# Expert results weighted inside the loop and summed in memory by an adding scatter

## The diff under test

Each finished row is multiplied on VectorE by its gate weight inside the loop. The weights come by two more indirect gathers per tile, of the 8 probabilities of each pair's token, from an array in device memory that is stored there in the first turn. The scatter adds its rows into one array of token rows (`compute_op=ALU.add`), which is set to zero at the start, 4.25 MB with its dummy rows. The end reads this array in eight groups of 512 tokens and takes their maxima. The calculation of the probabilities and of the rows' targets moves ahead, and the selection of each pair's two weights is dropped.

```diff
@@ -45,7 +45,7 @@
     FULL = 2 * T // TW
     NT = FULL + 2 * (E - 2)
     NU = 2 * NT
-    DUMMY = 2 * T
+    DUMMY = T
     CW = C * E
     SB = T // NB
     assert C * 2 == NB and SB * 2 == P and HK == 2 and MK == 4
@@ -57,7 +57,8 @@
         def sem(name):
             return ctx.enter_context(nc.semaphore(name))
 
-        pair_rows = nc.dram_tensor("pair_rows", [2 * T + 2 * P, H], F32, kind="Internal").ap()
+        sum_rows = nc.dram_tensor("sum_rows", [T + 2 * P, H], F32, kind="Internal").ap()
+        prob_rows = nc.dram_tensor("prob_rows", [T, E], F32, kind="Internal").ap()
 
 
 
...
@@ -94,8 +95,8 @@
             words = slots[2][:, n * HALF:(n + 1) * HALF].bitcast(F16)
             onehot_r.append(words[:, 0:P * HC].rearrange("p (c r two) -> p c r two", r=P, two=2))
             onehot_t.append(words[:, P * HC:].rearrange("p (c t two) -> p c t two", t=NU, two=2))
-        y_low = slot_words(2, C * H)
-        y_high = stage[:, 0:C * H]
+        zeros = slots[2][:, SLOT - CH:SLOT]
+        y_sum = slot_words(2, C * H)
         x_res = x_tok
 
 
...
@@ -349,6 +345,10 @@
             load_expert(0, 0)
             sp.wait_ge(expert_in[0], 16)
             sp.sem_inc(raw_ready, FILL)
+            sp.wait_ge(zeros_set, 1)
+            sp.dma_start(sum_rows[0:T, :].rearrange("(p r) h -> p (r h)", p=P).rearrange("p (b z) -> p b z", z=CH),
+                         zeros.unsqueeze(1).to_broadcast([P, C * H // CH, CH])).then_inc(zeroed, 16)
+            sp.dma_start(sum_rows[T:T + 2 * P, :].rearrange("(p r) h -> p (r h)", p=P), zeros[:, 0:2 * H]).then_inc(zeroed, 16)
             sp.wait_ge(gateT_turned, NX)
             sp.wait_ge(chunks_done, EC)
             sp.dma_start(ring[:, SLOT:2 * SLOT].bitcast(F32), ring[:, 0:SLOT].bitcast(F32)).then_inc(side_copied, 16)
@@ -378,15 +378,11 @@
 
 
 
-            wait_scatters(0)
-            for n in range(4):
-                sp.dma_start(quarter(y_low, n), token_rows(pair_rows, 0, n)).then_inc(low_in[n], 16)
-                sp.wait_ge(low_in[n], 16)
-
-            sp.wait_ge(chunks_done, FILL * E)
-            for n in range(4):
-                wait_scatters(2 + n if n < 3 else 1)
-                sp.dma_start(quarter(y_high, n), token_rows(pair_rows, T, n)).then_inc(high_in[n], 16)
+            for g in range(NG):
+                wait_scatters(g)
+                sp.dma_start(group_of(y_sum, g).rearrange("p (c h) -> p c h", c=CG),
+                             sum_rows[g * CG * P:(g + 1) * CG * P, :].rearrange("(c p) h -> p c h", p=P)
+                             ).then_inc(sum_in[g], 16)
 
...
@@ -443,6 +439,7 @@
             step(count(dummy_no[:, :].rearrange("p (a b) -> p a b", b=2), [[0, NU // 2], [P, 2]],
                        base=DUMMY - T // 2, mult=1))
             pool.sem_inc(consts_ready, 1)
+            nc.gpsimd.memset(zeros, 0.0).then_inc(zeros_set, 1)
 
...
@@ -494,8 +492,20 @@
                     pool.wait_ge(put_set, 2 * i + 2)
                     pool.sem_inc(dma_go, 1)
                     nc.gpsimd.indirect_dma_start(
-                        pair_rows, bass.IndirectOffsetOnAxis(ap=put_now[h][:, 0:1].bitcast(U32), axis=0),
-                        y[h][:, :], None).then_inc(scattered[h], 16)
+                        sum_rows, bass.IndirectOffsetOnAxis(ap=put_now[h][:, 0:1].bitcast(U32), axis=0),
+                        y[h][:, :], None, compute_op=ALU.add).then_inc(scattered[h], 16)
+
+            def gather_weights(tile, n):
+                i = tile + n
+                for h in range(2):
+                    nc.gpsimd.tensor_copy(weight_now[h][:, :], weight_row[:, bass.ds(2 * i + h, 1)]).then_inc(weight_set, 1)
+                for h in range(2):
+                    pool.wait_ge(weight_set, 2 * i + 2)
+                    pool.sem_inc(dma_go, 1)
+                    nc.gpsimd.indirect_dma_start(
+                        weights_in[h][:, :], None, prob_rows,
+                        bass.IndirectOffsetOnAxis(ap=weight_now[h][:, 0:1].bitcast(U32), axis=0)
+                    ).then_inc(weighted[h], 16)
 
             def add_bias(tile, n):
                 part = x_res[:, bass.ds((tile + n) * H, H)]
@@ -512,18 +522,17 @@
                     gather(tile, n + 2)
                 if n < FULL:
                     add_bias(tile, n)
-                if isinstance(tile, int) and n == 1:
+                if isinstance(tile, int) and n == 0:
                     pool.wait_ge(put_ready, 1)
+                    pool.wait_ge(prob_stored, 16)
+                    pool.wait_ge(zeroed, 32)
                 if later(tile, n, 1):
                     scatter(tile, n - 1)
+                if not last:
+                    gather_weights(tile, n)
 
             turns(pool, turn)
 
-
-            pool.wait_ge(low_scaled, 4)
-            pool.wait_ge(high_scaled, 1)
-            last = slice(3 * QC * H, C * H)
-            nc.gpsimd.tensor_tensor(y_high[:, last], y_high[:, last], y_low[:, last], ALU.add).then_inc(high_summed, 1)
 
         @block.scalar
         def _(act):
...
@@ -583,6 +592,8 @@
                 act.wait_ge(distances, n - 1)
                 nc.scalar.activation(onehot_r[n], onehot_r[n], ACT.Relu, scale=-1.0, bias=one_e[:, 0:1]
                                      ).then_inc(rows_high, 1)
+            act.wait_ge(logits_ready, 1)
+            nc.scalar.activation(prob[:, :], prob[:, :], ACT.Exp).then_inc(exp_done, 1)
 
             def expert(tile, n):
                 if isinstance(tile, int) and n < 2:
@@ -605,8 +616,8 @@
 
                 i = tile + n
                 if isinstance(tile, int) and n == 0:
-                    act.wait_ge(logits_ready, 1)
-                    nc.scalar.activation(prob[:, :], prob[:, :], ACT.Exp).then_inc(exp_done, 1)
+                    act.wait_ge(prob_ready, 1)
+                    act.dma_start(prob_rows.rearrange("(p c) e -> p (c e)", p=P), prob[:, :]).then_inc(prob_stored, 16)
                     return
                 done = act.value_load(pace_i[0:1, bass.ds(i, 1)], min_val=EC, max_val=FILL * E)
                 goal = act.value_load(pace_i[0:1, bass.ds(i + 1, 1)], min_val=EC, max_val=FILL * E)
@@ -635,20 +646,6 @@
             turns(act, turn)
 
 
-            for n in range(4):
-                act.wait_ge(low_in[n], 16)
-                for c in range(n * QC, (n + 1) * QC):
-                    part = y_low[:, c * H:(c + 1) * H]
-                    last = nc.scalar.activation(part, part, ACT.Copy, scale=pair_w[:, 0, c:c + 1])
-                last.then_inc(low_scaled, 1)
-
-            act.wait_ge(high_in[3], 16)
-            for c in range(3 * QC, C):
-                part = y_high[:, c * H:(c + 1) * H]
-                last = nc.scalar.activation(part, part, ACT.Copy, scale=pair_w[:, 1, c:c + 1])
-            last.then_inc(high_scaled, 1)
-
-
             for g in range(NG):
                 act.wait_ge(qT_done, g + 1)
...
@@ -877,24 +867,21 @@
 
             def results_rows():
 
-                V.tensor_scalar(tab_k[:, :], p_table[1][:, 0:NU], 0.0, float(T), ALU.not_equal, ALU.mult)
-                step(V.scalar_tensor_tensor(tab_v[:, :], tab[:, :], 0.0, dummy_no[:, :], ALU.is_equal, ALU.mult))
-                step(V.tensor_tensor(tab_v[:, :], tab_v[:, :], tab_k[:, :], ALU.add))
-                V.scalar_tensor_tensor(put_row[:, :], tab_x[:, :], T / 2 - 1.0, tab_v[:, :], ALU.add, ALU.add
-                                       ).then_inc(put_ready, 1)
-
-            def weights_of_pairs(part):
-
-                if part == 0:
-                    dve.wait_ge(exp_done, 1)
-                    step(V.tensor_reduce(top[:, :], by_ce(prob[:, :]), AX.X, ALU.add))
-                    step(V.reciprocal(top[:, :], top[:, :]))
-                    step(V.tensor_tensor(by_ce(prob[:, :]), by_ce(prob[:, :]), over_e(top[:, :]), ALU.mult))
-                elif part == 1:
-                    pick(pair_w[:, 0, :], is_first, prob, is_first)
-                elif part == 2:
-                    pick(pair_w[:, 1, :], is_second, prob, is_second)
-
+                V.tensor_scalar(tab[:, :], tab[:, :], 0.0, None, ALU.is_equal)
+                step(V.tensor_scalar(tab_f[:, :], tab_x[:, :], T / 2 - 1.0, None, ALU.add))
+                V.tensor_tensor(tab_v[:, :], tab[:, :], dummy_no[:, :], ALU.mult)
+                step(V.tensor_scalar(tab_c[:, :], tab_f[:, :], 1.0 / P, 0.5 / P - 0.5, ALU.mult, ALU.add))
+                V.tensor_tensor(put_row[:, :], tab_f[:, :], tab_v[:, :], ALU.add)
+                step(V.tensor_scalar(tab_c[:, :], tab_c[:, :], MAGIC, MAGIC, ALU.add, ALU.subtract))
+                V.tensor_scalar(tab_x[:, :], tab_f[:, :], float(C), None, ALU.mult)
+                step(V.tensor_scalar(tab_c[:, :], tab_c[:, :], -float(C * P - 1), None, ALU.mult))
+                V.tensor_tensor(weight_row[:, :], tab_x[:, :], tab_c[:, :], ALU.add).then_inc(put_ready, 1)
+
+            def probabilities():
+                dve.wait_ge(exp_done, 1)
```

(76 more changed lines are left out.)

## The program it belongs to

```python
gate_w = softmax(rms_norm(x) @ wg_W + wg_b + (cond @ gg_W + gg_b))
topk_w, topk_i = top_k(gate_w, 2)
cw = sum(one_hot(topk_i, E) * topk_w[..., None], axis=-2)
h1 = relu(einsum('bsh,ehm->bsem', x, W1) + b1)
h2 = relu(einsum('bsem,emn->bsen', h1, W2) + b2)
out_e = einsum('bsen,enh->bseh', h2, W3) + b3
s = einsum('bseh,bse->bsh', out_e, cw)
# the FFN behind it: s is quantized by one scale for the whole array
i_scale = max(abs(s)) / 127.0
q = clip(round(s / i_scale), -128, 127)
out = x + (einsum('bsk,ok->bso', q, q_weight) * w_scale * i_scale + bias)
```

## Where the time went without the edit

| what | value |
|---|---|
| time, median of 3 | 543.56 us |
| profiled execution: its own time, span | 544.54 us, 542.6 us |
| TensorE matmul busy | 484.9 us (89%) |
| VectorE busy | 314.5 us (58%) |
| ScalarE busy | 308.9 us (57%) |
| GpSimd busy | 207.4 us (38%) |
| read from, written to device memory | 44.78 MB, 13.37 MB |
| scatters (70) issue to landing, min, median, max | 2.4, 2.5, 5.9 us |
| mean granted clock | 0.941 |

### One profiled run, no edit

One profiled execution on the slowest core, in us unless ns is written; L12 is line 12 of the kernel. 1 busy time (PEld: TensorE's weight loads), 2 busy tenths in 40 slices (PEclk: granted clock), 3 DMA queues, 4 the chain that ended last, 5 costly groups with the idle time before them and its releaser, 6 DMA issues.

```text
span 542.6 us, 13017 instructions
## 1 busy us (share of the span) xinstructions
PE 484.9 (89%) x3905; PEld 457.8 (84%) x3906; DVE 314.5 (58%) x488; ACT 308.9 (57%) x592; POOL 207.4 (38%) x351
## 2 busy tenths in 40 slices
PE   7938599999999999999999999999999999984364
PEld 2217499999999999999999999999999999983353
DVE  4698555476436744764377443853774763344876
ACT  5735564475457744854577446844874754448332
POOL 5000424445434445444344454533444443331300
PEclk9968599999999999999999999999999999996568
DMA  8579518215111231151112311151111157442218
GB/s 276 223 249 305 184 39 316 66 49 198 44 48 39 75 157 48 48 193 58 39 39 77 155 54 43 48 203 39 39 39 45 52 150 238 138 118 95 77 39 272
DMA packets 27872, 62.55 MB, mean 115 GB/s; under 512 B 3024, under 2 KB 19920, under 8 KB 26576
## 3 DMA queue, kind: packets, MB, share of 16 engines
q1 hardware_dynamic: 20384, 42.03, 22.1%
q0 software_dynamic: 6912, 18.88, 10.8%
q10 hardware_dynamic: 560, 1.44, 1.0%
HBM read 44.78 MB, written 13.37 MB: 107 GB/s over the span
## 4 chain that ended last, share of the span: by engine, by line
PE 78%; DVE 8%; DMA 6%; ACT 3%; issue 2%; POOLq 1%; SPq 1%; POOL 0%; DVEq 0%; ACTq 0%
PE bank L1120 19%; PE bank L1124 18%; PE bank L1121 18%; PE bank L1147 7%; PE bank L1149 6%; PE bank L1148 6%; DMA stage<-in_w 3%; PE bank L1132 3%; DVE room L1003 2%; DMA rows<-in_x,take_row 1%; DMA stage<-pair_rows 1%; POOLq L53 1%; SPq L343 1%; ACT stage L648 1%; PE bank L1204 1%
## 5 line engine op out<-in xcount | busy, mean ns | idle before, releaser
L599 ACT ACTIVATE bank<-bank,packed_sb 128x256 f32<-128x256 f32 x280 | 113.1, 443 | 148.6 <-PE bank L1124 135.8
L1120 PE MATMUL bank<-h1T_rounded,ring 128*128 128x256 f32 x560 | 139.1, 282 | 0.9 <-DVE h1T_rest L907 0.9
L1121 PE MATMUL bank<-h1T_rounded,ring 128*128 128x256 f32 x560 | 139.0, 281 | 0.0
L907 DVE TENSOR_TENSOR h2T_rest<-bank,h2T_rounded 128x512 fp32r<-128x512 f32 x70 | 47.0, 688 | 102.8 <-ACT h2T_rounded L602 102.8
L1120 PEld LDWEIGHTS bank<-h1T_rounded,ring 128*128 128x128 f32 x560 | 105.4, 188 | 1.3 <-issue 1.3
L1121 PEld LDWEIGHTS bank<-h1T_rounded,ring 128*128 128x128 f32 x560 | 105.4, 188 | 0.0
L496 POOL DMA_INDIRECT pair_rows<-y_both,put_now x70 | 76.0, 1085 | 60.3 <-DVE y_both L932 39.3
L1147 PE MATMUL bank<-ring,h2T_rounded 128*128 128x256 f32 (+1 forms) x280 | 83.0, 297 | 7.5 <-issue 7.5
L1124 PE MATMUL bank<-h1T_rest,ring 128*128 128x256 f32 x560 | 89.3, 281 | 0.0
L480 POOL DMA_INDIRECT rows<-in_x,take_now x72 | 71.3, 990 | 41.2 <-POOL take_now L476 30.2
L679 DVE TENSOR_TENSOR ring<-stage,ring (+1 forms) x60 | 69.7, 1221 | 21.8 <-ACT ring L539 21.8
(11 more groups left out here) (209 smaller groups left out, 702.8 us busy)
## 6 DMA issues: line engine op xcount, KB each, us to landing
stage<-in_w SPq DMA_DIRECT2D x8, 2048.0 KB, 8.2
slot<-in_xT SPq DMA_DIRECT2D x8, 512.0 KB, 9.2
ring<-ring SPq DMA_DIRECT2D x1, 4096.0 KB, 18.0
room<-in_x SPq DMA_DIRECT2D x8, 512.0 KB, 11.0
room<-pair_rows SPq DMA_DIRECT2D x4, 1024.0 KB, 5.5
stage<-pair_rows SPq DMA_DIRECT2D x4, 1024.0 KB, 5.4
out<-room SPq DMA_DIRECT2D x8, 512.0 KB, 3.7
rows<-in_x,take_now POOLq DMA_INDIRECT x72
```

Source lines behind the costliest of these rows:

```text
L599: last = nc.scalar.activation(part, part, ACT.Relu, bias=bias[:, bass.ds(e * MK + (2 * b + m), 1)])
L907: V.tensor_tensor(dst[1][:, col], psum[b][:, :], dst[0][:, col].bitcast(F32), ALU.subtract).then_inc(ready, 1)
L1120: PE.matmul(dst, rounded, part, start=(k == 0), stop=False)
L1121: PE.matmul(dst, rest, part, start=False, stop=False)
```

## A guess before measuring

The prediction took TensorE to bound the kernel inside the loop. From 543.6 us it summed -7.0 us at the end, +2 us in the loop and +1.5 us at the start to 540.1 us, and forecast 540.0 us, range 534 to 551 us.

## Measured

Slower: a run takes 4.8% more time than it did.

The changed kernel takes 569.43 us, the median of 4 runs (567.28 to 571.56), against 542.97 us before: a ratio of 1.0482, 95% interval 1.0454 to 1.051. It is slower by 26.5 us, and outside the range that was forecast.

A forecast was written before the change was run, and what follows sets the result against it.

The forecast's parts named there:

- The end: After the experts' last matmul: scaling and sum dropped, last maximum halved, multiplies and a slower scatter added, -7.0 us in all.
- The start: Before the loop: zeroing 4.25 MB overruns a stretch of nearly idle DMA engines and delays side copy and token loads, +1.5 us.
- The loop: Over all turns: new gathers use nearly all of GpSimd's slack, TensorE mostly stays fed, VectorE sometimes stalls for weights, +2 us.
- 3.5 us of new gathers per tile: In the loop on GpSimd: two more gathers with their copies and the gaps before them, 3.5 us in all.
- 4.0 us of slack on GpSimd: In the loop: GpSimd waited 124.9 us in 31 turns for TensorE's transposes, 4.0 us each.
- VectorE's multiplies: At the end: two added multiplies of 128x256 behind the last bias, about 0.7 us.
- The strongest way to the other side: In the loop: adding scatter costs GpSimd 0.5 us more per call, its turn becomes 12.9 us and sets the pace, 568 us.

## Review

### Why the prediction was wrong

The forecast was 540.0 us, range 534 to 551; measured were 569.4 us. The main cause is the work that the change puts into each turn of the loop on GpSimd and on VectorE. From the fourth turn on the loop grew by 27.2 us: 15 us because GpSimd's list of work became longer than TensorE's turn, 9.4 us because of the two multiplies on VectorE, each found by taking the piece out, and 2.8 us are left, of which 1.8 us are shown to come from the addresses at which TensorE's inputs lay.

- **The end: -7.0 us forecast, -6.1 us measured, near by balance.** The stage from TensorE's last transposes to the end of the run went from 65.75 to 59.68 us. The forecast counted the chain from the last product of the experts to the maximum of the whole array, and this became only 4.9 us shorter (22.4 to 17.4 us). Scaling and sum, 3.31 and 4.77 us, fell away, and the last maximum was halved, as forecast. The last adding scatter landed in 3.82 us instead of 2.70 (1.5 us more had been allowed, 1.1 measured), and the last load took 1.0 us less. Not in the sum were 1.5 us on SyncE between scatter and load and 1.5 us by which six products that only keep TensorE busy outlasted the maximum. The other 1.2 us came behind the maximum, for which the sum had no term; the granted clock there was 0.86 instead of 0.78.
- **The start: +1.5 us forecast, +0.4 us measured.** The loads of the tokens did land later, as foreseen (15.1 us from issue at the median instead of 11.0), but TensorE's first transposes of gathered rows came only 0.4 us later.
- **The loop: this step failed. +2 us were charged, +32.3 us came.** 27.2 us of them came from the fourth turn on and 5.1 us before it. The prediction compared 3.5 us of new gathers per tile with 4.0 us of slack on GpSimd, and left the costlier issue of an adding scatter out of this sum; it stood only in the sentence on the other side. The adding scatter costs GpSimd 1.72 us to issue where the plain one cost 1.09, two per tile. With 3.5 us for weights and 1.2 us for scatters on some 7.8 us of old work (11.83 less 4.0 us of slack) the list is 12.5 us; in the changed kernel it took 12.15 us where nothing disturbs it, against TensorE's turn of 11.83 us before, and 14.3 us where VectorE splits weights. Of that last step 2.0 us are two copies of one word per partition, which took 2.33 us instead of 0.30 beside the splits; the prediction had no term for this, and no run took it away alone. With any of three pieces taken from the list (GpSimd's bias additions, the adding in the scatter, or the gathers of the weights) the kernel took 554.6, 552.1 and 556.0 us, and the loop from its fourth turn 396.7 to 396.9 us in all three, 15 us less than the 411.9 us of the full change. That the pieces have nothing else in common is what shows the cause.
- **Not the latency of the weights.** VectorE waited 22.2 us for them, but with GpSimd's bias additions alone left out, and the weights gathered and awaited as in the full change, the loop took 396.9 us from its fourth turn, the same as with no gathers of weights at all. With the gathers moved a turn ahead the wait fell to 4.9 us and the kernel took 592.4 us; VectorE then waited 76.5 us for scatters.
- **VectorE's multiplies: priced only at the end, not in the loop.** They take 0.35 us each, with the gap ahead of them about 0.8 us per tile, in an order in which, in about 14 of the 35 turns, four splits of 1.2 us follow, and TensorE's next inputs stand behind those. With the gathers left out the kernel took 556.0 us, with the multiplies left out as well 546.1 us; TensorE's four longest turns went from 13.3 to 12.6 us, and the loop from its fourth turn from 396.9 to 387.5 us. The share of idle VectorE time over the whole run, 42%, says nothing of these turns.
- **The second expert's load: not foreseen, 5.1 us.** The change computes the rows' targets earlier, and the load that waits for them started at 74.5 instead of 80.0 us, on top of the row gathers of the third tile. With the load alone held back, the first three turns took 31.8 us instead of 38.4 us and the kernel 566.0 us; about half of the gain was given back in later turns.
- **The strongest way to the other side** (an adding scatter that costs GpSimd 0.5 us more per call makes it set the pace, 568 us) came out near the time and named a real mechanism: the issue grew by 0.6 us. That its time fits is partly luck, though: it put 28 us on GpSimd's pace, of which 15 us are shown to be so, and the rest of the loss came from the multiplies, the addresses and the early load. The chance of 0.21 for a slower kernel was too low: a list with 4.0 us of slack and 3.5 us of known additions has none left for a cost that has no row.

### What to carry to other kernels

Before work is moved into a pipelined loop, add up the whole list of the engine that receives it, gaps and index copies included, and compare it with the turn of the bounding engine, also in the turns in which other engines stretch that list: here 6 us saved once at the end were paid for with 0.9 us on average in each of 35 turns. A cost that has no row yet belongs into the sum at its upper bound when the slack is nearly used up. Where calculations move earlier, look at which transfers wait for them, since such a transfer also starts earlier and can meet another that was alone before.

### What the runs showed of the hardware

- Issuing an indirect DMA of 128 rows of 1 KB with addition costs GpSimd 1.63 us at the median, without addition 1.02 us; from issue to landing they take 3.9 and 2.4 us. The Trainium skill, DMA: Bandwidth & Descriptors, section "SWDGE vs HWDGE vs iDMA", says that a DMA which accumulates can be issued from GpSimd only; no run here tried another engine.
- The two copies of one word per partition that GpSimd does right behind an adding scatter took 0.88 us, behind a plain one 0.30 us.
- Two GpSimd copies of one word per partition took 2.33 to 2.38 us instead of 0.30 us while VectorE ran subtractions with both inputs in SBUF. The issue of a scatter at the same place took 1.77 us instead of 1.63.
- Four small buffers, 72 bytes per partition, allocated ahead of the tiles that TensorE multiplies made its undisturbed turn 11.95 us instead of 11.83, at a granted clock of 1.00 in both; allocated behind them the turn was 11.83 us again. Which of the shifted tiles matters, and which addresses are good ones, was not tried.
